# Linear attention in pairs: the next pair's projection and bias moved into the current turn, halves folded elsewhere, another order on ScalarE and VectorE

**Profiler page.** One profiled execution on the slowest core, in us unless ns is written; L12 is line 12 of the kernel. 1 busy time (PEld: TensorE's weight loads), 2 busy tenths in 40 slices (PEclk: granted clock), 3 DMA queues, 4 the chain that ended last, 5 costly groups with the idle time before them and its releaser, 6 DMA issues. The chain is left out here.

```text
span 2124.8 us, 43098 instructions
## 1 busy us (share of the span) xinstructions
PE 1806.1 (85%) x11614; PEld 1227.0 (58%) x11615; DVE 1300.6 (61%) x3761; ACT 1113.9 (52%) x3629; POOL 978.7 (46%) x1371
## 2 busy tenths in 40 slices
PE   4665689999989779999998968999999999979990
PEld 2544355655553345556554436767667677758880
DVE  3777466666643356666663334777676667767675
ACT  3443366666653246666665225665565556634445
POOL 0000345454520044454543028687787777854342
PEclk9776799999999889999999969999999999989995
DMA  3001995000000000000000020000000000002213
GB/s 116 25 25 34 132 136 64 0 0 0 0 6 0 12 1 1 0 0 0 0 0 1 0 84 1 4 10 6 9 8 6 11 6 7 11 25 60 56 51 124
DMA packets 67469, 54.84 MB, mean 26 GB/s; under 512 B 6656, under 2 KB 61312, under 8 KB 66816
## 3 DMA queue, kind: packets, MB, share of 16 engines
q1 hardware_dynamic: 62976, 44.38, 11.8%
q0 software_dynamic: 4352, 8.95, 1.3%
HBM read 42.28 MB, written 28.48 MB: 33 GB/s over the span
## 5 line engine op out<-in xcount | busy, mean ns | idle before, releaser
L553 POOL TENSOR_TENSOR b_rot<-b_k_unit,b_tables 128x512 f32<-128x512 f32 x64 | 81.6, 1275 | 345.7 <-DVE b_k_unit L918 203.2
L632 PE MATMUL banks<-ident,b_rot 128*128 128x128 f32 x1024 | 147.6, 293 | 61.5 <-DVE b_rot L923 37.4
L808 ACT ACTIVATE b_prob<-banks,b_neg,b_q_scale 128x128 f32<-128x128 f32 x256 | 115.8, 452 | 118.9 <-DVE b_neg L954 118.9
L632 PEld LDWEIGHTS banks<-ident,b_rot 128*128 128x128 f32 x1024 | 118.2, 149 | 92.2 <-issue 55.5
L623 PE MATMUL banks<-b_wqkv,b_h 128*128 x256 | 127.2, 621 | 14.7 <-POOL b_h L548 8.0
L1673 DVE TENSOR_REDUCE c_neg<-banks 128x1 f32<-128x128 f32 x256 | 72.4, 283 | 105.0 <-PE banks L1404 88.6
L660 PE MATMUL banks<-ident,b_prob 128*128 128x128 f32 x768 | 112.3, 282 | 21.8 <-ACT b_v L795 20.8
L810 ACT ACTIVATE b_prob<-banks,b_neg,b_q_scale 128x192 f32<-128x192 f32 x256 | 128.8, 503 | 0.0
L952 DVE TENSOR_REDUCE b_mx<-banks 128x2 f32<-128x256 f32 x128 | 53.8, 421 | 118.2 <-PE banks L652 118.2
L1315 POOL TENSOR_SCALAR c_prob<-c_prob,c_inv_sum 128x128 f32<-128x128 f32 x128 | 77.1, 603 | 102.7 <-DVE c_inv_sum L1679 102.1
L1556 ACT ACTIVATE c_prob<-banks,c_neg 128x128 f32<-128x128 f32 x128 | 46.9, 366 | 146.0 <-DVE c_neg L1674 146.0
(11 more groups left out here) (354 smaller groups left out, 5365.3 us busy)
## 6 DMA issues: line engine op xcount, KB each, us to landing
expert_rows<-in_pad SPq DMA_DIRECT2D x8, 2064.0 KB, 43.2
d_x_row<-expert_rows SPq DMA_DIRECT2D x72, 64.5 KB, 1.8
d_w<-in_d_w SPq DMA_DIRECT2D x2, 2048.0 KB, 11.6
x_fea<-in_x_fea SPq DMA_DIRECT2D x16, 128.0 KB, 2.2
x_tok<-in_x SPq DMA_DIRECT2D x16, 128.0 KB, 2.2
out_x<-d_res SPq DMA_DIRECT2D x8, 256.0 KB, 2.3
b_wqkv<-in_b_wqkv SPq DMA_DIRECT2D x1, 1536.0 KB, 8.4
d_w<-in_c_w SPq DMA_DIRECT2D x1, 1536.0 KB, 11.2
```

Source lines behind the costliest of these rows:

```text
L553: nc.gpsimd.tensor_tensor(by_head(rot_k[j][:, 0, :]), by_head(k_unit[:, :]), table(l, 2, j), ALU.mult)
L632: last = mm(bank(b)[:, c * P:(c + 1) * P], src[:, w, c * P:(c + 1) * P], M.ident[:, :], is_transpose=True, start=(w == 0), stop=(w == 1))
L808: a(own_p[:, k, 0:P], bank(b)[:, 0:P], ACT.Exp, bias=own_n[:, k, 0:1], scale=q_scale[u][:, 0, 2 * p + k:2 * p + k + 1], accum_out=own_s[:, ...
```

**Old kernel.**

- median of three runs: 2127.44 us
- the profiled execution's own time: 2126.66 us
- its span: 2124.8 us
- TensorE busy, whole span: 1806.1 us (85%)
- VectorE busy, whole span: 1300.6 us (61%)
- ScalarE busy, whole span: 1113.9 us (52%)
- GpSimd busy, whole span: 978.7 us (46%)
- granted TensorE clock, mean: 0.937
- in the 80 us from 80 to 160 us: TensorE, VectorE, ScalarE, GpSimd busy: 54.34, 59.81, 37.45, 5.67 us
- granted clock in these 80 us: 0.76

**Task.**

```python
def _kernel(x):
    return jax.nn.silu(x) + 0.5
q = x + x @ Wq.T + bq
ks = x[None] + jnp.einsum('bnc,kdc->kbnd', x, Wk) + bk[:, None, None, :]
vs = x[None] + jnp.einsum('bnc,kdc->kbnd', x, Wv) + bv[:, None, None, :]
...
q = _kernel(q)
ks = _kernel(ks)
q = q / (jnp.linalg.norm(q, axis=-1, keepdims=True) + 1e-06)
ks = ks / (jnp.linalg.norm(ks, axis=-1, keepdims=True) + 1e-06)
...
states = jnp.einsum('kbhnd,kbhne->kbhde', ks, vs)
state = jnp.prod(states, axis=0)
out = jnp.einsum('bhnd,bhde->bhne', q.astype(jnp.float32), state)
...
out = (out - mu) * jax.lax.rsqrt(var + 1e-05) * ln_g + ln_b
out = out @ Wo.T + bo
...
x = _layernorm(x + out)      # then a local transformer, causal attention and experts
```

**Patch.**

`over_pairs` now knows three kinds of stages: of the pair before (LAST), of this pair (THIS) and of the pair after (NEXT). The key/value projection, the query projection and the addition of the bias become NEXT stages: TensorE projects keys and values of the next pair behind this pair's states, and its queries ahead of reading this pair's states. The loads of `x_fea` are issued one pair earlier. The addition of 0.5 disappears from VectorE: for the squares it becomes the activation's bias (`Square(x + 0.5)`), for the keys it becomes part of the scaling (`(k + 0.5) * inv`), and for the queries GpSimd writes `q + 0.5` to a new buffer `q_half`, which reading the states uses. On ScalarE keys come ahead of queries in silu, the output's roots stand between silu and squares, the residual's roots behind the norms, and the silu table is loaded ahead of storing x1. On VectorE the residuals stand behind the scaling of the keys, the bias of the next pair ahead of scaling the output.

```diff
--- before.py
+++ after.py
@@ -83,23 +83,26 @@
     return ap.unsqueeze(len(ap.shape)).broadcast_to(list(ap.shape) + [width])
 
 
+LAST, THIS, NEXT = -1, 0, 1
+
+
 def over_pairs(eng, stages):
 
 
     PAIRS = SEQ // 2
 
-    def both(i, first_ones, last_ones):
-        for is_last, stage in stages:
-            if is_last and last_ones:
+    def pair(i, *kinds):
+        for kind, stage in stages:
+            if kind in kinds:
                 for u in range(2):
-                    stage(i - 1, 2 * (i - 1) + u, u)
-            if not is_last and first_ones:
-                for u in range(2):
-                    stage(i, 2 * i + u, u)
-    both(0, True, False)
-    with eng.Fori(0, PAIRS - 1) as k:
-        both(k + 1, True, True)
-    both(PAIRS, False, True)
+                    k = i + kind
+                    stage(k, 2 * k + u, u)
+    pair(-1, NEXT)
+    pair(0, THIS, NEXT)
+    with eng.Fori(0, PAIRS - 2) as k:
+        pair(k + 1, LAST, THIS, NEXT)
+    pair(PAIRS - 1, LAST, THIS)
+    pair(PAIRS, LAST)
 
 
 def linear_attention(nc, M, dram):
@@ -117,6 +120,7 @@
         q = [sb(f"q{u}", [P, TOK]) for u in range(2)]
         k_sq = [sb(f"k_sq{u}", [P, TILES, HALF]) for u in range(2)]
         q_sq = [sb(f"q_sq{u}", [P, TOK]) for u in range(2)]
+        q_half = [sb(f"q_half{u}", [P, TOK]) for u in range(2)]
         norm = [sb(f"norm{u}", [P, TILES, 3 * LA_H]) for u in range(2)]
         inv = [sb(f"inv{u}", [P, TILES, 3 * LA_H]) for u in range(2)]
         state0 = [sb(f"state0{u}", [P, P]) for u in range(2)]
@@ -153,22 +157,35 @@
         def _(sp):
             xf_v = dram["x_fea"].rearrange("c (s t) -> s c t", t=TOK)
             xt_v = dram["x"].rearrange("s (j p) c -> s p j c", p=P)
-            with sp.Fori(0, SEQ // 2) as i:
+            def load_fea(i):
                 for u in range(2):
-                    n = i * 2 + u
-                    sp.wait_ge(kv_made, C + n - 1)
-                    sp.dma_start(x_fea[u][:, :], xf_v[n, :, :]).then_inc(x_fea_loaded[u], 16)
+                    sp.wait_ge(q_made, C + i * 2 + u - 1)
+                    sp.dma_start(x_fea[u][:, :], xf_v[i * 2 + u, :, :]).then_inc(x_fea_loaded[u], 16)
+
+            def load_tok(i):
                 for u in range(2):
-                    n = i * 2 + u
-                    sp.wait_ge(x1_ready, C + n - 1)
-                    sp.dma_start(x_tok[u][:, :, :], xt_v[n, :, :, :]).then_inc(x_tok_loaded[u], 16)
+                    sp.wait_ge(x1_ready, C + i * 2 + u - 1)
+                    sp.dma_start(x_tok[u][:, :, :], xt_v[i * 2 + u, :, :, :]).then_inc(x_tok_loaded[u], 16)
+
+            load_fea(0)
+            with sp.Fori(0, SEQ // 2 - 1) as i:
+                load_fea(i + 1)
+                load_tok(i)
+            load_tok(SEQ // 2 - 1)
 
         @block.gpsimd
         def _(pool):
             pool.sem_inc(biased, C)
+            pool.sem_inc(halves, C)
             pool.wait_ge(M.ready_a, M.READY_A)
             gate(pool, spare)
             with pool.Fori(0, SEQ // 2) as i:
+                for u in range(2):
+                    pool.wait_ge(q_silu, C + i * 2 + u + 1)
+                    gate(pool, spare)
+                    pool.wait_ge(out_made, C + i * 2 + u - 1)
+                    gate(pool, spare)
+                    nc.gpsimd.tensor_scalar(q_half[u][:, :], q[u][:, :], 0.5, None, ALU.add).then_inc(halves, 1)
                 for u in range(2):
                     pool.wait_ge(x_tok_loaded[u], i * 16 + 16)
                     gate(pool, spare)
@@ -181,9 +198,12 @@
             pe.wait_ge(M.ready_a, M.READY_A)
             mm = nc.tensor.matmul
 
-            def project(i, n, u):
+            def project_q(i, n, u):
+                pe.wait_ge(state_ready, C + n - 1)
+                mm(bank(X(u))[:, 0:TOK], M.a_wq[:, :], x_fea[u][:, :], start=True, stop=True).then_inc(q_made, 1)
+
+            def project_kv(i, n, u):
                 pe.wait_ge(x_fea_loaded[u], i * 16 + 16)
-                mm(bank(X(u))[:, 0:TOK], M.a_wq[:, :], x_fea[u][:, :], start=True, stop=True).then_inc(q_made, 1)
                 pe.wait_ge(norms, C + n - 1)
                 for j in range(TILES):
                     last = mm(bank(K0(u) + j), x_fea[u][:, j * P:(j + 1) * P], M.a_wkv[:, :], start=True, stop=True)
@@ -225,12 +245,13 @@
             def read_states(i, n, u):
                 pe.wait_ge(state_ready, C + n + 1)
                 pe.wait_ge(x1_stored, C + n - 1)
+                pe.wait_ge(halves, C + n + 1)
                 for j in range(TILES):
-                    last = mm(bank(Y(u))[:, j * P:(j + 1) * P], q[u][:, j * P:(j + 1) * P], state[u][:, :], start=True, stop=True)
+                    last = mm(bank(Y(u))[:, j * P:(j + 1) * P], q_half[u][:, j * P:(j + 1) * P], state[u][:, :], start=True, stop=True)
                 last.then_inc(out_made, 1)
 
-            over_pairs(pe, ((False, project), (True, turn_o), (False, query_norms), (True, project_o), (False, make_states),
-                            (True, turn_x1), (False, read_states)))
+            over_pairs(pe, ((LAST, turn_o), (THIS, query_norms), (LAST, project_o), (THIS, make_states), (NEXT, project_kv),
+                            (LAST, turn_x1), (NEXT, project_q), (THIS, read_states)))
 
         @block.scalar
         def _(act):
@@ -247,22 +268,21 @@
                 a(rstd[u][:, :], lnv[u][:, :], ACT.Exp, scale=-0.5).then_inc(out_sem, 1)
 
             def silus(i, n, u):
-                if u == 0:
-                    nc.scalar.preload_act_table_set(SILU_SET)
-                act.wait_ge(q_made, C + n + 1)
-                act.wait_ge(out_made, C + n - 1)
-                a(q[u][:, :], bank(X(u))[:, 0:TOK], ACT.Silu, bias=M.a_bq[:, :]).then_inc(q_silu, 1)
                 act.wait_ge(kv_biased, C + n + 1)
                 a(kv[u][:, :, 0:HALF], kv[u][:, :, 0:HALF], ACT.Silu).then_inc(k_silu, 1)
+                act.wait_ge(q_made, C + n + 1)
+                act.wait_ge(halves, C + n - 1)
+                a(q[u][:, :], bank(X(u))[:, 0:TOK], ACT.Silu, bias=M.a_bq[:, :]).then_inc(q_silu, 1)
                 if u == 1:
                     nc.scalar.preload_act_table_set(LN_EXP_SET)
 
             def make_squares(i, n, u):
-                act.wait_ge(halves, C + 2 * n + 2)
                 act.wait_ge(k_norm2, C + n - 1)
                 act.wait_ge(q_norm2, C + n - 1)
-                a(k_sq[u][:, :, :], kv[u][:, :, 0:HALF], ACT.Square).then_inc(squares, 1)
-                a(q_sq[u][:, :], q[u][:, :], ACT.Square).then_inc(squares, 1)
+                act.wait_ge(k_silu, C + n + 1)
+                a(k_sq[u][:, :, :], kv[u][:, :, 0:HALF], ACT.Square, bias=M.half[:, :]).then_inc(squares, 1)
+                act.wait_ge(q_silu, C + n + 1)
+                a(q_sq[u][:, :], q[u][:, :], ACT.Square, bias=M.half[:, :]).then_inc(squares, 1)
 
             def roots_of_norms(i, n, u):
                 act.wait_ge(k_norm2, C + n + 1)
@@ -274,15 +294,17 @@
                 a(norm[u][:, :, :], norm[u][:, :, :], ACT.Exp, scale=0.5).then_inc(norms, 1)
 
             def store_x1(i, n, u):
+                if u == 0:
+                    nc.scalar.preload_act_table_set(SILU_SET)
                 act.wait_ge(x1_turned, C + n + 1)
                 a(M.xb[:, 0, bass.ts(n, TOK)], bank(Y(u))[:, 0:TOK], ACT.Copy).then_inc(x1_stored, 1)
 
-            over_pairs(act, ((False, silus), (False, make_squares), (False, roots_of_norms), (True, lambda i, n, u: root(own_r, r_rstd, n, u, r_var)),
-                             (True, store_x1), (False, lambda i, n, u: root(own_o, o_rstd, n, u, o_var))))
+            over_pairs(act, ((THIS, silus), (LAST, lambda i, n, u: root(own_o, o_rstd, n, u, o_var)), (THIS, make_squares), (THIS, roots_of_norms),
+                             (LAST, lambda i, n, u: root(own_r, r_rstd, n, u, r_var)), (LAST, store_x1)))
 
         @block.vector
         def _(dve):
-            for s in (kv_biased, halves, k_norm2, k_scaled, state_ready, o_var, o_normed, o_fea_ready, r_var, x1_ready):
+            for s in (kv_biased, k_norm2, k_scaled, state_ready, o_var, o_normed, o_fea_ready, r_var, x1_ready):
                 dve.sem_inc(s, C)
             v = nc.vector
             own, own_s, own_o, own_r = (Steps(dve, x, k) for x, k in zip(own_v, (2, 1, 5, 4)))
@@ -308,12 +330,6 @@
             def normalise_o(i, n, u):
                 dve.wait_ge(o_rstd, C + n + 1)
                 normed(on[u], o[u], u, o_normed)
-
-            def add_halves(i, n, u):
-                dve.wait_ge(q_silu, C + n + 1)
-                v.tensor_scalar(q[u][:, :], q[u][:, :], 0.5, None, ALU.add).then_inc(halves, 1)
-                dve.wait_ge(k_silu, C + n + 1)
-                v.tensor_scalar(kv[u][:, :, 0:HALF], kv[u][:, :, 0:HALF], 0.5, None, ALU.add).then_inc(halves, 1)
 
             def gain_and_bias(i, n, u):
                 dve.wait_ge(o_turned, C + n + 1)
@@ -339,7 +355,7 @@
                 own.link(v.reciprocal(inv[u][:, :, :], norm[u][:, :, :]))
```

(11 more changed lines are left out.)

**Forecast.** No engine is full in the linear-attention stage; each pair is one dependence chain of 22.28 us. A gain of 3.05 less 0.45 is 2.6 us a pair, about 18 us over seven turns: 2109 us, between 2098 and 2119.

**After the run.** Faster: a run takes 1.0% less time than it did.

The changed kernel takes 2105.73 us (median of four runs, 2104.04 to 2109.91) beside 2127.99 us for the kernel before on the same chip: the ratio is 0.9898, with a 95% interval of 0.9878 to 0.9918. That is 22 us less; forecast were 18 us less, 2109 us.

The account below looks back on a forecast made before the run.

Parts of the forecast that it names:

- From the first square to finished states 9.0 us instead of 12.04: Linear-attention turn, first half: with residuals behind key scaling, states finish 9.0 us after the first square, not 12.04.
- The largest gain comes from the order on VectorE: Linear-attention stage: moving both residuals behind the scaling of the keys gives the largest gain, 3.05 us a pair.
- the term of 3.05 us: First half of a pair's turn: the gain a pair expected from VectorE's new order.
- The second half takes 10.7 us, with a first projection partly at half clock: Finished states to next squares: 10.7 us instead of 10.24, 0.45 us worse; about 1.9 us of projection at half clock.
- The sum of turns, 18 us: Linear-attention loop: 3.05 less 0.45 is 2.6 us a pair, over seven turns about 18 us gained.
- Dropping the two vector additions helps; the half given to GpSimd costs nothing: Second half of the turn: dropping VectorE's additions helps, unsized; GpSimd's half ends before the states are ready, costing nothing.
- The strongest way to the other side: the clock stays at 0.50 through the projections: TensorE at 0.50 through projections, queries and reading: 3.1 us more a turn, kernel near 2131 us; chance of slower 0.04.
- the 0.95 us already counted: TensorE's first projection: extra cost of running about 1.9 us of it at half clock.

Follow-up runs that it names:

- the order on VectorE alone: Kernel before, with only VectorE's residuals put behind the scaling of the keys and their normalisation behind the product of the states: 2133.17 us, ratio 1.0029.
- everything but that order: Changed kernel, with VectorE's residuals back ahead of the scaling of the keys and their normalisation ahead of the product of the states: 2132.43 us, ratio 1.0034.

**Why the forecast held, and which of its steps did not.**

**The main cause.** The 22 us are made by two parts of the change together, neither of which gained when it was run without the other: on VectorE the residuals moved behind the scaling of the keys, and on TensorE the next pair's projections moved into the gap that this opens. A turn runs from one pair's first key square (ScalarE squares the new keys) to the next pair's; the states are finished when TensorE's state matmuls end. One turn in four kernels, read from the timelines:

| | first key square to finished states | finished states to next key square | turn |
|---|---|---|---|
| before | 12.04 | 10.24 | 22.28 us |
| the order on VectorE alone | 8.12 | 15.75 | 23.87 us |
| everything but that order | 12.38 | 10.55 | 22.93 us |
| both | 8.19 | 9.80 | 17.99 us |

Apart from the first of the seven turns, which is short in every kernel, turns took 22.0 to 22.5 us before, 23.8 to 24.0 us with the order alone, 22.0 to 23.5 us with everything but the order, and 16.8 to 18.9 us with both.

With the order alone the whole kernel took 1.0029 of the time before (1.0016 to 1.0043), with everything but the order 1.0034 (1.0021 to 1.0046), with both 0.9898. The order brings the states 3.9 us forward, but it makes x1 of the pair before later. Where TensorE must turn x1 before it reads the states and projects, it idles for 2.25 us, and then reads the states and projects at a granted clock of 0.50 (3.22 us for the first sequence's keys and values instead of 1.88). Where the projection of the next pair needs nothing of x1 and stands in that place, the same wait is filled with 3.6 us of work at full clock, and x1 is ready when TensorE comes to it.

Two kernels that both add the halves on VectorE and load the features early show the same step from the other side: with VectorE's order and the projection left in its old place the seven turns took 150.51 us, and with the projections ahead, and ScalarE's new order, 124.55 us. Two things stay open. ScalarE's new order (the output's roots behind silu and no longer ahead of it) came with the projections in every run, so its share and theirs are not separated. And everything but the order was measured with table loads that the change brings in, on which more below; without these projecting ahead might gain some 4 us of the turns by itself, an estimate, which is still little beside the 27 us that VectorE's order then adds (151.88 to 124.84 us for the seven turns).

**"From the first square to finished states 9.0 us instead of 12.04".** Right, and a little cautious. It was 8.93 and 8.94 us in two of the seven turns, where the clock was at half through all of the state matmuls (3.78 and 3.79 us), 8.0 to 8.2 us in four, where it rose during them (2.86 to 3.07 us), and 8.33 us in the first, at half clock too.

**"The largest gain comes from the order on VectorE".** Wrong as it stood. The forecast added the order's gain and the projection's cost as two independent terms. With the order alone the first half of the turn did get 3.9 us shorter, but the second got 5.5 us longer, and the kernel 0.3% slower. So the term of 3.05 us reaches the turn only together with the other part; the sum came out because both were in the change.

**"The second half takes 10.7 us, with a first projection partly at half clock".** The half clock hardly came. With 1.9 us of projection at 1.2 GHz the forecast had 4.7 us for the pair's projections; they took 3.60 us in four of the seven turns, where the clock was back at 1.00 before they began, and 3.75 to 3.83 us in the other three. The forecast had kept the clock's timing of the kernel before, where TensorE idled for 3.48 us ahead of the state matmuls. The new order takes this gap away. With everything but the order, where TensorE idled for 3.49 us there, the projections took 4.39 us in the turn of the table. The rest of the 10.7 us was given without terms. Instead there was a cost that was not foreseen: a table load of 1.28 us at the head of ScalarE's loop, in five of the seven turns on the path, ahead of the first silu. With it the half took 9.8 to 10.0 us, and 8.77 us in the turn behind the loop, which has none. Taking five such loads away (by loading the table once more before the loop) shortened the seven turns from 124.84 to 119.48 us. The Trainium skill, "ScalarE: Activation LUTs", section "What ACT_TABLE_LOAD costs", gives about 1283 ns for the load and about 1380 ns of drain with it; the trace agrees with the load, but shows no drain here: the load starts 0.01 us after the activation ahead of it ends, the next activation 0.02 us after the load, and a load taken away saved 1.07 us.

**The sum of turns, 18 us.** It was 25.4 us, because of the two misses above (about 0.8 us and 0.7 to 1.9 us in most turns, both on the cautious side): six of the turns gained 3.1 to 5.5 us, 4.1 us in the mean and not 2.6. The forecast also counted seven equal turns. The first has no pair before it; it took 17.06 us already in the kernel before and gained only 0.6 us, which is 2 us on the other side.

**What the forecast left out: the end of the stage.** It counted loop turns only. Behind the loop ScalarE now loads a table ten times, where it loaded none before: four times ahead of a Ln, four times ahead of an Exp and twice for silu, because the silu table is asked for although no silu follows; the stretch from the last pair's first square to the last stored x1 grew from 24.56 to 30.36 us. Without that request it took 24.17 us, and the kernel 2099.61 us. So the forecast of 2109 us was close to the measured 2105.73 us partly because a gain of the turns that was set 7 us too low met a loss of 5.8 us that was not seen. That is luck. Another 2 us of the gain came up in the blocks behind the stage, and no run explains them.

**"Dropping the two vector additions helps; the half given to GpSimd costs nothing".** The second is right: in one turn GpSimd wrote both from 136.78 to 138.44, and the state matmuls began only at 144.57. The first is not borne out. With all additions of a half back on VectorE the kernel took 0.9888 of the time before (0.9867 to 0.9909), and the same seven turns 124.55 us instead of 124.84. The 1.4 us a turn fall into the time in which ScalarE loads a table and takes roots. Folding the half into the square is not free either: the median key square went from 622 to 706 ns. The Trainium skill, "ScalarE: Activation LUTs", section "What ACT_TABLE_LOAD costs", puts a bias given as a column at about 93 ns; the trace's 84 ns is close.

**"The strongest way to the other side: the clock stays at 0.50 through the projections".** It did not happen in the changed kernel. With the order alone a part of it did: the clock was at 0.50 through reading the states, the first queries and most of the first projection. Its price, 3.1 us a turn, was given without terms. Doubling what TensorE took here at full clock for projections, queries and reading (3.60, 1.03 and 1.05 us) adds 5.7 us, less the 0.95 us already counted 4.7 us, if all of it is on the path; that is an estimate.

**What to carry to other kernels.**

When work on one engine is moved out of the way of a chain, ask what it feeds and what waits behind that in program order on the other engines; a gain on one chain and a filler for the gap it opens have to be judged together, not added. Count the prologue and the end of a software pipeline like a turn of its own. After any reordering on ScalarE, read its table loads from the trace: those at a loop's head and between alternating functions are put there by the build and not by the source, and here they cost 5.4 and 6.2 us.

**What the runs showed of the hardware that was not expected.**

- TensorE's granted clock followed the order of work of VectorE. In the changed kernel it went from 0.50 to 1.00 between 145 and 146 us, during the state matmuls; in the kernel before, where an idle gap of 3.48 us stood ahead of them, only at about 173.4 us, some 5.6 us after they had begun, and with the order alone it was at 0.50 for most of the first projection. Which of the busy stretches ahead of it the clock goes by was not tested.
- A queue of DMA issues keeps its order: with x1 late, the load of x_fea, whose own condition had long been met, was issued only at 154.71 behind two loads that waited for x1, and TensorE waited for it until 156.93. Issuing it ahead of them was worth some 7 us of the kernel, a part of it by the clock.
